# A fused macaron block on one core: the count of filler matmuls set from two to none

**Profile.** One profiled execution on the slowest core, in us unless ns is written; L12 is line 12 of the kernel. 1 busy time (PEld: TensorE's weight loads), 2 busy tenths in 40 slices (PEclk: granted clock), 3 DMA queues, 4 the chain that ended last, 5 costly groups with the idle time before them and its releaser, 6 DMA issues.

```text
span 3966.4 us, 74013 instructions
## 1 busy us (share of the span) xinstructions
PE 3473.6 (88%) x22079; PEld 2066.8 (52%) x22372; DVE 2633.4 (66%) x7347; ACT 1690.6 (43%) x3059; POOL 1202.3 (30%) x2308
## 2 busy tenths in 40 slices
PE   5788999899988988989889898898988988989897
PEld 3454555545554555545555455554555545555454
DVE  5676666757667576775767756666667675676754
ACT  1335344353443534435434454344443444434534
POOL 0124322242322432234222342223332234223333
PEclk9899999999999999999999999999999999999999
DMA  2000000100001001010010100101001010000000
GB/s 56 19 17 20 19 4 20 24 13 19 9 16 34 2 20 22 2 35 2 20 23 2 35 2 20 22 4 33 4 18 23 11 26 10 12 19 17 17 19 4
DMA packets 54429, 68.77 MB, mean 17 GB/s; under 512 B 6728, under 2 KB 52048, under 8 KB 52368
## 3 DMA queue, kind: packets, MB, share of 16 engines
q1 hardware_dynamic: 52080, 62.10, 7.4%
q10 hardware_dynamic: 1920, 1.57, 0.1%
HBM read 9.13 MB, written 4.19 MB: 3 GB/s over the span
## 4 chain that ended last, share of the span: by engine, by line
PE 66%; DVE 18%; issue 6%; ACT 4%; POOL 3%; DMA 1%; ACTq 1%; SPq 1%; DVEq 0%; POOLq 0%
PE bank L776 8%; PE bank L684 7%; PE bank L678 7%; PE bank L695 6%; PE bank L567 6%; PE bank L762 6%; PE bank L576 6%; PE bank L722 5%; DVE nmax L1295 4%; PE bank L529 2%; PE bank L542 2%; PE bank L724 2%; DVE stats L1060 1%; ACT work L915 1%; DVE XN L1084 1%
## 5 line engine op out<-in xcount | busy, mean ns | idle before, releaser
L1295 DVE TENSOR_REDUCE nmax<-bank 128x1 f32<-128x512 f32 (+3 forms) x1408 | 853.7, 638 | 306.9 <-PE bank L724 288.3
L915 ACT ACTIVATE work<-bank 128x512 f32<-128x512 f32 x1280 | 728.9, 597 | 542.0 <-PE bank L762 401.5
L1010 POOL TENSOR_SCALAR_AFFINE_SELECT work<-work 128x256 f32<-128x256 f32 (+1 forms) x1280 | 462.8, 366 | 1051.2 <-ACT work L915 1037.5
L974 POOL TENSOR_TENSOR work<-work 128x512 f32<-128x512 f32 x384 | 492.0, 1283 | 753.5 <-DVE work L1227 461.9
L722 PE MATMUL bank<-Ks,Qs 128*128 128x128 bf16 (+3 forms) x1937 | 506.4, 306 | 85.7 <-DVE nmax L1295 55.5
L1227 DVE SCALAR_TENSOR_TENSOR work<-work,bank 128x512 f32<-128x512 f32 x384 | 263.3, 686 | 452.2 <-PE bank L684 408.0
L695 PEld LDWEIGHTS bank<-w,work 128*128 128x128 f32 x3072 | 406.0, 195 | 175.9 <-issue 151.8
L762 PE MATMUL bank<-Qs,Ks 128*128 128x256 bf16 (+3 forms) x1930 | 438.1, 302 | 62.7 <-DVE nmax L1295 41.4
L678 PE MATMUL bank<-xT,w 128*128 128x512 f32 x768 | 413.4, 620 | 78.9 <-ACT work L877 78.3
L695 PE MATMUL bank<-w,work 128*128 128x128 f32 x3072 | 412.7, 279 | 6.9 <-POOL work L974 6.9
L684 PE MATMUL bank<-xT,w 128*128 128x512 f32 x768 | 408.4, 614 | 8.4 <-DVE work L1227 7.6
(11 more groups left out here) (153 smaller groups left out, 4239.1 us busy)
## 6 DMA issues: line engine op xcount, KB each, us to landing
Qs<-Qs SPq DMA_DIRECT2D x64, 384.0 KB
Qs<-q_part SPq DMA_DIRECT2D x96, 128.0 KB
Ks<-k_part SPq DMA_DIRECT2D x288, 32.0 KB
Xin<-in_x SPq DMA_DIRECT2D x16, 256.0 KB, 5.0
out_x<-X SPq DMA_DIRECT2D x16, 256.0 KB, 2.3
w<-in_w SPq DMA_DIRECT2D x3, 768.0 KB
Qs<-nmaxT ACTq DMA_DIRECT2D x128, 12.0 KB
Qs<-Qs SPq DMA_DIRECT2D x32, 48.0 KB
```

Of the source, the lines that this page charges most:

```text
L915: A(E[s][:, m % RING, :], bank[:, ring_bank(("t", (g, u)), s), :], ACT.Exp, scale=float(HD) ** -0.5).then_inc(e_ready[s].sem, 1)
L974: G.tensor_tensor(gT[s][:, u % GR, :], upT[s][:, u % 2, :], h1T[s][:, u % 2, :], ALU.mult)\
L1295: V_.tensor_reduce(nmax[s][:, g % 2, heads[0]:heads[0] + c, t], src, AX_X, ALU.max, negate=True).then_inc(mx_used[s].sem, 1)
```

**Timings so far.**

| | us |
|---|---|
| median of 3 runs | 3963.4 |
| lowest, highest | 3956.62, 3968.62 |
| the profiled execution | 3968.11 |
| its span | 3966.4 |
| PE busy in it | 3473.6 (88%) |
| DVE busy in it | 2633.4 (66%) |
| ACT busy in it | 1690.6 (43%) |

**Reference program.**

```python
x = x + 0.5 * ffn0(layernorm(x))     # 8 experts, top 2, hidden 128
x = x + attn0(layernorm(x))          # one causal head of 128
x = x + 0.5 * ffn0(layernorm(x))
x = x + 0.5 * ffn1(layernorm(x))     # see below
n = layernorm(x); Q, K, V = n @ Wq, n @ Wk, n @ Wv
x = x + n + ((Q @ K.T) @ V) @ P      # no softmax
x = x + 0.5 * ffn1(layernorm(x))
# ffn1(z): a = z + heads(rmsnorm(z)) @ wo    16 causal heads of 8, 4 key heads, rotary
#          a + moe(rmsnorm(a))               4 experts, top 2, silu, hidden 384
```

**Change tried.** The constant that is handed to every call of `keep_warm` goes from 2 to 0, so its loop issues nothing. The tile of zeros and its memset stay, and so does the order of all other instructions.

```diff
-    WARM = 2
+    WARM = 0
 
             def keep_warm(b, count):
 
                 for _ in range(count):
                     mm(bank[:, b, :], identb[:, :], zeros[:, 0, :], start=True, stop=True)
```

**Outcome.** Slower: a run takes 1.0% more time than it did.

| | before | after |
|---|---|---|
| median | 3963.53 us of 4 runs | 4005.40 us of 4 runs |
| lowest, highest | 3956.62, 3968.62 us | 4002.71, 4012.32 us |
| ratio | 1 | 1.0104, 95% interval 1.0085 to 1.0122 |

A forecast was written before the change was run, and what follows sets the result against it. The prediction took PE to bound most of the kernel, less clearly around the normalisations. From 3963 us it took 48 us of gain and added 21 us for the clock, giving 3936 us, with a range of 3870 to 4015.

The forecast's parts named there:

- PE bounds most of the kernel: Whole kernel: the chain of waits runs over PE for 66% of the span and over DVE for 18%.
- The gain: At the 832 removed fillers: 2% of the span, about 80 us, on their line; 60% taken, 48 us faster.
- The clock: Without fillers in the gaps: some 25 more falls of 1.7 us, about half where PE bounds, 21 us slower.
- about 80 falls: Over the span before: a mean clock of 0.966 loses 135 us, taken as about 80 falls of 1.7 us.
- The half that was taken to reach the time: Of some 25 more falls, about half lies where PE bounds: 25 x 1.7 x 0.5 = 21 us.
- The strongest way to the other side: At most of 128 normalisations fillers hold the clock: 80 more falls, 136 us lost, about 4050 us; slower by over 0.3%: 0.32.

The follow-up runs named there:

- 576 fillers: Against the kernel before: the two fillers kept in ticks 1 and 2 and behind the output projection, none in tick 3; 3980.4 us, ratio 1.0058.

**Why the prediction was wrong.**

The kernel got slower by 42 us, where 3936 us, 27 us faster, had been forecast. The measured 4005 us lay inside the stated range, the direction was wrong.

**The main cause is TensorE's granted clock.** Without the matmuls of zeros it fell more often at the normalisations, 52 times instead of 16 within 6 us of their transposes, and stayed down longer: 493 us at 1.2 GHz instead of 266 us, mean clock 0.938 instead of 0.966. In a stretch where the transposes behind the fillers started after 10.13 us with them and after 10.14 us without, the kernel without them then lost 3.3 us at 1.2 GHz. With seven matmuls of 8 columns in the place of each pair of fillers, which hold PE for 0.36 us where the pair holds it for 0.43 us, the clock was 0.935 and the kernel took 4049 us: holding PE's place without holding its clock did not bring the time back. And executions of one and the same kernel differ with the clock too: over 44 executions of seven kernels, each set against its own kernel's mean, a us more at 1.2 GHz goes with 0.30 us more of time (standard error 0.03). At that price the 227 us more are 68 us, which outweighs what the removal gained. Which of the two drives the other such a line does not say; the stretch does, as the work in it slowed down only behind the fall.

Point by point:

- *"PE bounds most of the kernel, but around the normalisations it waits for DVE."* Right, though of the four windows of 3 us that were read for it three have DVE busy for 2.6 to 2.9 us, and the other for 1.50 us. It is why removing 160 us of PE's work brought so little: 106 us of it turned into idle time.
- *The gain: 2% of the span lies on the fillers' line in the chain of waits, 60% of that is 48 us.* This was too high for its place. The two traces have the same 7347 VectorE instructions in the same order; cut at the same ones into 64 stretches, the 21 in which the time at 1.2 GHz grew by no more than 0.5 us became 13 us shorter together, and a straight line through all 64 gives 28 us (standard error 11) for no change in the clock. A share of the chain says where the time was spent, not what takes its place: where the transposes started 10.13 us into a stretch with fillers and 10.14 us without, they waited for DVE's end both times.
- *The clock: some 25 falls more, each of 1.7 us, half of them on the path, 21 us.* This is the step that turned the sign. The number of falls was nearly right (21 more; 36 more within 6 us of a normalisation's transposes and 15 fewer elsewhere), the size was not. The 135 us that a clock of 0.966 loses were spread over about 80 falls, when there were 50, and so each was priced at 1.7 instead of 2.7 us; it was read from one fall, and a short one. And the falls grew longer, from 5.3 us on average to 6.9 us. That the fillers in the three ticks of a normalisation also filled the later ones of a series of gaps is a likely reason, but it is not shown. The 227 us more at 1.2 GHz are 113 us of lost speed, where 25 x 1.7 = 43 us had been put; 89 us of it fell on PE while it worked. The half that was taken to reach the time was about right: 63 of the 113 us, by the line below. The 21 us should have been about 63 to 89 us: the straight line through the 64 stretches has a slope of 0.28 us for each us at 1.2 GHz (standard error 0.03), 0.28 x 227 = 63.
- *The strongest way to the other side: the fillers do hold the clock at most normalisations, 80 falls more, 4050 us.* Its direction is what happened: what the fillers did for the clock was worth more than what they cost. Its count was not: 21 falls more, each of them larger. All outcomes slower by over 0.3% had been given a chance of 0.32 together.

The sum with the measured sizes: some 30 us gained from the holds, some 70 us lost through the clock. The split is not settled to better than that; only the net of 42 us is measured. A price of the holds without any clock was not isolated by a run, as the matmuls of 8 columns held PE for somewhat less time than the fillers and added instructions.

The Trainium skill, "TensorE: Matmul & The Clock Gate", section "A second HAM failure mode: psum-queue depth-cycling", describes a kernel whose TensorE idles briefly between groups of matmuls and so swings between the two clock levels. The trace agrees: the fall at 2921 us in the kernel after comes behind idle times of 1.09 and 0.21 us, inside one of 1.70 us, with PE busy for 1.10 of 3.00 us, and no long wait at all.

**What to carry to other kernels.**

Where an in-order TensorE waits in short gaps for another engine, filler matmuls can pay although nobody reads them: here 0.43 us of them in each tick of a normalisation were worth 42 us of 3963. Price such a filler from both sides, with the time at the lower clock (2 x (1 - clock) x span) and with what would really move earlier without it, and read the second from the engine that ends the wait, not from the filler's share of the chain. Number and place matter as much as presence: twice as many made the kernel 60 us slower, and six in one place ahead of the wait, with none elsewhere, made it 79 us slower. With these six the transposing of the normalised rows started 1.43 us after the rows were ready, on average, against 0.74 us before.

**What the runs showed of the hardware that was not expected.**

The clock fell without any long idle time: after 3.00 us with PE busy for 1.10 us and no wait longer than 1.70 us it was granted 0.50 for 10 us, while with PE busy for 1.80 us in the same place it kept 1.00. With 2912 matmuls of 8 columns in the places of the fillers PE's busy time was 3547.4 us, more than the 3473.6 us before (an estimated 3500 us at most, as records of 293 matmuls are missing from that trace), and the clock was 0.935 against 0.966. So a higher busy time in the profile did not go with a higher clock.

The clock also differs between executions of one kernel: 0.951 to 0.959 in seven executions with 576 fillers, and their times, 3996.1 to 3970.5 us, follow it.
